# A graph layer on one core: where y's normalized rows are transposed, for 39 of 49 groups of edges

### What is the reference?

```python
h = jnp.maximum(_layernorm(x, axis=-1), 0.0)
# first layer: maximum of the messages of each destination
msg = jnp.concatenate([h[dst], h[src] - h[dst]], axis=-1) @ W + b
agg = jax.ops.segment_max(msg, dst, num_segments=N)
agg = jnp.where(jnp.isfinite(agg), agg, 0)
x = x + jax.nn.relu(agg)
h = jnp.maximum(_layernorm(x, axis=-1), 0.0)
# second layer: messages weighted by a softmax over all edges, and summed
row, col = (src, dst)
att_in = jnp.concatenate([(h @ W_node + b_node)[row], (h @ W_node + b_node)[col], edge_attr @ W_edge + b_edge], axis=-1)
alpha = jax.nn.softmax(att_in @ W_att + b_att, axis=0)
g = jax.nn.gelu(jnp.concatenate([h[row], h[col], edge_attr], axis=-1) @ W_m1 + b_m1)
g = jax.nn.gelu(g @ W_m2 + b_m2)
x = x + jnp.zeros_like(h).at[col].add(alpha * (g @ W_m3 + b_m3))
```

### What was edited?

In the first pass TensorE transposes the normalized rows of y of the groups 0 to 38 (TURNED = 49 - 9 - 1 = 39), ten groups behind the gathers, into one of the two banks that also take the transposed source rows; ScalarE copies the result back over the same segment of big. TensorE's transposes of gathered rows wait for that copy before they use the bank again. In the table pass VectorE's scan reads these 39 groups from big, and TensorE transposes only the other ten into bank 2 or 3.

```diff
@@ -252,6 +252,8 @@
         a_links_y = sem("a_links_y")
         b_links_y = sem("b_links_y")
         normed_y = sem("normed_y")
+        a_turned_y = sem("a_turned_y")
+        a_kept_y = sem("a_kept_y")
         s_idx_y = sem("s_idx_y")
         s_ones_row = sem("s_ones_row")
 
@@ -314,6 +316,7 @@
         PIECES = N // PIECE
         assert (N - PIECES * PIECE) % 16 == 0
         LATE = 9
+        TURNED = G - LATE - 1
         A_GATHERS = 2 * TPG * 16
         GATHERS = TPG * 16
         QUARTER = EP // 4
@@ -839,11 +842,16 @@
 
             def spread_b(n):
                 d, m = n % 2, mirrored(n)
-                over(dve, b_turned_y, n)
+                if m < TURNED:
+                    over(dve, a_kept_y, TURNED - 1)
+                    turned = segment(m)
+                else:
+                    over(dve, b_turned_y, n)
+                    turned = bank[2 + d]
                 over(dve, b_first, n - 2, 2)
                 over(dve, b_hd, n - 1)
                 dve.tensor_tensor_scan(hd[:, d, ::-1], flags[:, m * GE + 1:(m + 1) * GE + 1][:, ::-1],
-                                       bank[2 + d][:, ::-1], hd[:, 1 - d, 0:1], ALU.mult, ALU.max
+                                       turned[:, ::-1], hd[:, 1 - d, 0:1], ALU.mult, ALU.max
                                        ).then_inc(b_hd, 1)
 
             def stats_b(n):
@@ -965,8 +973,16 @@
                 d = n % 2
                 over(pe, a_normed, n)
                 over(pe, a_relu, n - 2)
+                over(pe, a_kept_y, min(n - LATE - 1, TURNED - 1))
                 turn(bank[d], lambda j: tile(xn, d, j))
                 turn(bank[2 + d], lambda j: tile(xn, d, TPG + j)).then_inc(a_turned, 1)
+
+            def turn_y_a(n):
+                m = n + LATE + 1
+                if n < TURNED:
+                    pe.wait_ge(normed_y, n + 1)
+                    over(pe, a_relu, m - 2)
+                    turn(bank[m % 2], lambda j: big[:, n * GE + j * P:n * GE + (j + 1) * P]).then_inc(a_turned_y, 1)
 
             def messages_a(n):
                 d = n % 2
@@ -989,12 +1005,14 @@
                 turn(maxima(n), lambda j: tile(run, d, j)).then_inc(a_back, 1)
 
             in_order(G, [(1, turn_a), (0, lambda n: keys_a(n, 0)), (2, messages_a), (0, lambda n: keys_a(n, 1)),
-                         (3, back_a)])
+                         (3, back_a), (LATE + 1, turn_y_a)])
 
             def turn_y_b(n):
                 d, m = n % 2, mirrored(n)
                 if n < LATE:
                     pe.wait_ge(normed_y, G - LATE + n + 1)
+                if m < TURNED:
+                    return
                 over(pe, b_hd, n - 2)
                 turn(bank[2 + d], lambda j: big[:, m * GE + j * P:m * GE + (j + 1) * P]).then_inc(b_turned_y, 1)
 
@@ -1132,11 +1150,16 @@
                     over(act, a_spilled, n, 16)
                     norm_y(n)
 
+            def keep_y_a(n):
+                if n < TURNED:
+                    over(act, a_turned_y, n)
+                    act.activation(segment(n), bank[(n + LATE + 1) % 2][:, :], ACT.Copy).then_inc(a_kept_y, 1)
+
             act.wait_ge(s_weights, 16)
             act.wait_ge(s_keys, 1)
             act.wait_ge(s_unsorted, 1)
             in_order(G, [(0, copy_a), (1, relu_a), (0, lambda n: signs_a(n, 0)), (2, bias_a),
-                         (0, lambda n: signs_a(n, 1)), (LATE, norm_y_a)])
+                         (0, lambda n: signs_a(n, 1)), (LATE, norm_y_a), (LATE + 1, keep_y_a)])
 
             def relu_b(n):
                 d = n % 2
```

### What does the profiler show before the change?

How to read it: one execution, slowest core, us unless ns; L and a number is a source line. 1 busy time by engine, 2 the same in 40 slices (tenths; PEclk the granted TensorE clock), 3 DMA queues, 4 the chain that set the end, 5 groups by cost and what they waited for, 6 DMA issues and landing times.

```text
span 1326.5 us, 13860 instructions
## 1 busy us (share of the span) xinstructions
PE 698.5 (53%) x3547; PEld 492.7 (37%) x3547; DVE 756.6 (57%) x2588; ACT 472.0 (36%) x1328; POOL 757.3 (57%) x796
## 2 busy tenths in 40 slices
PE   1144543454443544465238887786878554335430
PEld 0122322232232332243136766675766332223220
DVE  3247665677566775577855656555564644336431
ACT  1123353445444544365225333333335322112210
POOL 6566645666566665662445455545450666676665
PEclk9976766666676776677669899989899766578665
DMA  4633334454344343442213233333232222223221
GB/s 138 210 104 109 110 92 132 130 136 119 107 118 145 113 140 114 126 134 90 71 52 88 84 106 94 87 101 91 81 103 75 56 77 67 64 87 91 85 67 36
DMA packets 58343, 133.67 MB, mean 101 GB/s; under 512 B 17246, under 2 KB 18065, under 8 KB 57350
## 3 DMA queue, kind: packets, MB, share of 16 engines
q1 hardware_dynamic: 33030, 84.56, 20.6%
q0 software_dynamic: 25088, 47.56, 13.2%
q10 hardware_dynamic: 144, 0.63, 0.1%
HBM read 98.00 MB, written 64.16 MB: 122 GB/s over the span
## 4 chain that ended last, share of the span: by engine, by line
another core or an unknown queue 33%; issue 17%; PE 17%; DVE 16%; ACT 10%; POOL 3%; DMA 1%; POOLq 0%; DVEq 0%; ACTq 0%
PE bank L931 5%; DVE bst L631 3%; DVE xn L685 3%; ACT compared L1105 3%; ACT big L1125 3%; PE bank L1030 2%; PE bank L1018 2%; DVE run L726 2%; PE bank L1016 2%; PE bank L1017 2%; POOL out_dram L523 2%; DVE bank L904 2%; PE bank L979 1%; PE bank L980 1%
## 5 line engine op out<-in xcount | busy, mean ns | idle before, releaser
L455 POOL DMA_INDIRECT xs<-table,idx_y x196 | 185.0, 944 | 179.1 <-DVE xn L685 103.8
L455 POOL DMA_INDIRECT xs<-in_x_dram,idx_src x196 | 188.5, 962 | 168.4 <-DVE xn L685 79.3
L523 POOL DMA_INDIRECT out_dram<-aux,idx_out x196 | 192.6, 982 | 130.4 <-DVE aux L919 71.2
L931 PE MATMUL bank<-ident,xn 128*128 128x128 f32 x784 | 140.6, 324 | 173.3 <-DVE xn L685 71.2
L455 POOL DMA_INDIRECT xd<-in_x_dram,idx_dst x196 | 187.9, 959 | 59.7 <-issue 59.7
L931 PEld LDWEIGHTS bank<-ident,xn 128*128 128x128 f32 x784 | 115.8, 170 | 244.8 <-issue 109.2
L931 PE MATMUL bank<-ident,run 128*128 128x128 f32 x392 | 76.5, 329 | 154.3 <-DVE run L911 88.8
L979 PE MATMUL bank<-hs,wp 128*128 128x512 f32 x98 | 76.6, 873 | 153.7 <-remote 82.2
L845 DVE TENSOR_TENSOR_SCAN hd<-flags,hd,bank 128x512 f32<-128x512 uint8 x49 | 62.6, 1278 | 123.8 <-issue 122.0
L1105 ACT ACTIVATE compared<-bank,src_key 128x252 bf16<-128x252 f32 x196 | 91.9, 486 | 105.6 <-remote 99.0
L685 DVE TENSOR_SCALAR xn<-xs,mean,rstd 128x128 f32<-128x128 f32 x392 | 110.9, 362 | 30.0 <-remote 18.2
(11 more groups left out here) (132 smaller groups left out, 1526.0 us busy)
## 6 DMA issues: line engine op xcount, KB each, us to landing
out_dram<-in_x_dram SPq DMA_DIRECT2D x48, 512.0 KB
table<-xs SPq DMA_DIRECT2D x49, 256.0 KB
table<-big SPq DMA_DIRECT2D x49, 256.0 KB
xd<-table SPq DMA_DIRECT2D x49, 256.0 KB
aux<-in_src_dram SPq DMA_DIRECT2D x49, 200.0 KB
aux<-in_eaT_dram SPq DMA_DIRECT2D x49, 128.0 KB
xs<-in_x_dram,idx_src POOLq DMA_INDIRECT x196
xd<-in_x_dram,idx_dst POOLq DMA_INDIRECT x196
```

The costliest lines, as they stand in the source:

```text
L455: pool.indirect_dma_start(tile(buf, u, j), None, source, bass.IndirectOffsetOnAxis(ap=index[:, c:c + 1], axis=0)).then_inc(done[u], 16)
L523: pool.indirect_dma_start(out, bass.IndirectOffsetOnAxis(ap=idx_out[:, c:c + 1], axis=0), tile(aux, u, j), None, bounds_check=last_row, oo ...
L931: ins = pe.transpose(dest[:, j * P:(j + 1) * P], source(j), ident[:, :])
```

### How fast was the old version?

| what | us |
|---|---|
| median of 3 runs (1313.12 to 1335.15) | 1322.06 |
| the profiled execution's own time | 1328.15 |
| its span in the trace | 1326.5 |
| TensorE matmuls busy (PE) | 698.5 |
| TensorE weight loads busy (PEld) | 492.7 |
| VectorE busy (DVE) | 756.6 |
| ScalarE busy (ACT) | 472.0 |
| GpSimd busy (POOL) | 757.3 |

### What did the forecast say?

It took TensorE, the engine closest to full, and VectorE's handover to its transposes to bound the table pass. The sum was 1322 - 24.5 + 5 + 6 = 1308 us, 8 times in 10 between 1286 and 1332.

### Did it help?

Slower: a run takes 4.8% more time than it did.

The kernel after the change takes 1383.11 us (median of 10 runs, 1377.04 to 1402.08), beside 1325.74 us (1312.94 to 1343.02) for the kernel before in 10 runs: a ratio of 1.0482, 95% interval 1.0432 to 1.0532. The two ranges do not overlap. The profiled execution of after took 1379.09 us, its span is 1377.5 us.

A forecast was written before the change was run, and what follows sets the result against it.

The forecast's parts named there:

- The table pass was to give 24.5 us, less 5: Table pass: 39 groups without y's transposes save 39 x 0.63 = 24.5 us, less 5 us for TensorE's other waits.
- the removed work lies on the path both when TensorE sets it and when VectorE hands over to it: Table pass: y's transposes, 0.63 us a group, count towards the time whether TensorE paces it or VectorE hands over.
- TensorE's 79 us of 100: Table pass: TensorE was the engine closest to full, 78.59 of 100 us busy in one stretch.
- the 12 transposes in the chain: Table pass: the last-ending chain runs from VectorE's normalizing into 12 transposes, 1.53 us, a third of them y's.
- the 0.63 us: Table pass: TensorE's time for y's transposes per group, from 27.0 us for 43 groups.
- The scan only changes where it reads: Table pass: VectorE's scan was to change only where it reads; no cost was charged for it.
- The first pass was to cost 6 us: First pass: the returning transposes and ScalarE's copy were charged 0.15 us a group, 39 x 0.15 = 6 us.
- both have room: First pass: TensorE, busy 48.91, and ScalarE, busy 47.99 of 100 us, have room for the added work.
- 1.4 us in all, most absorbed: First pass: gathered rows' next transposes wait 0.63 + 0.61 us and handovers, estimated 1.4 us a group, mostly absorbed.
- The slow case: First pass: ScalarE's copy held by TensorE's round, 1.4 us in 39 groups, 55 us: 1357 us; slower-by-over-2% chance 0.11.

### Why was the prediction wrong?

It forecast 1308 us, from 1286 to 1332, and the kernel took 1383.11 us for 1325.74. Neither the gain in the table pass nor the small cost in the first pass held. The main cause of the slower time is the wait that the change adds to the first pass: TensorE may transpose the next gathered rows only after ScalarE's copy of y, and it stands idle for that 10 us each time.

**The table pass was to give 24.5 us, less 5.** It gave nothing. With the table pass's part of the change alone the kernel took 1323.73 us beside 1325.76 (ratio 1.0024, 0.9978 to 1.0070). The step that failed is "the removed work lies on the path both when TensorE sets it and when VectorE hands over to it". TensorE's 79 us of 100 and the 12 transposes in the chain were read as a bound. But in that pass the signals of TensorE's matmuls came up to 9.7 us after the ends that the profile gives them. With plain loads in place of GpSimd's gathers there, the same pass, transposes and all, ran at 5.03 us a group in place of 6.90, with no late signal. So what filled the 6.90 us was not TensorE's work, and taking 0.63 us of it away only lengthened its waits, from 41.4 to 65.6 us in 43 groups. The sum itself was also too high: from the start of one stage of four transposes to the next it is 0.44 us at the clock of 2.4 GHz, and the 0.63 us counts an end that overlaps the next start. In the pass without gathers, taking them out moved 5.03 to 4.80 us a group.

The Trainium skill, page "Perfetto Trace Analysis", section "Tensor Engine Instruction (MATMUL, LD_WEIGHTS)", says that the profiler estimates the end of a TensorE instruction and does not observe it. The traces here agree that such an end need not be what other engines see: beside gathers the signals come up to 22.3 us after it. With plain loads they come 0.01 us after it on average.

**"The scan only changes where it reads"** missed a side effect. In the table pass a gather takes 943 ns, beside a scan from the bank too. Of 49 gathers that overlap a scan from big, 28 were lengthened, to 1461 ns on average and 1923 at most. All 28 began 0.11 to 0.94 us into a scan, and ended 0.75 to 0.77 us after it. The others kept 940 to 947 ns; among them are all that were under way when the scan began. In 43 groups that is 14.5 us more for GpSimd. It is not seen to set the time: with the transposes gone and the scan still on PSUM, the gathers were back at 943 ns and the kernel stood at a ratio of 0.9978 (0.9930 to 1.0026). The Trainium skill, page "SBUF — State Buffer", section "SBUF: two separate sides", describes a port pair that a VectorE instruction with two inputs in SBUF locks against one of GpSimd that reads SBUF, for the whole of it, whichever starts first. The gathers' times agree with that in one direction: of the two forms of the scan only the one with both flags and y in SBUF holds gathers up. The other direction is not seen: 17 scans from big began while a gather was under way, and each took 1283 to 1286 ns, like most of the others.

**The first pass was to cost 6 us.** It ends 53 us later in the traces, at 697.0 for 643.6 us, with 13.42 us a group for 12.18, and this is the main cause of the result: TensorE now waits for ScalarE's copy before it transposes the next gathered rows, and ScalarE comes to that copy only after stages that need TensorE's signals, which are late while GpSimd gathers. With all of the added work done, but TensorE not waiting for the copy, the kernel took 1334.69 us (ratio to the kernel before 1.0055, 0.9997 to 1.0113); the wait and the copy's source add the other 48 us. With the wait alone, no transposes and a copy in place, it took 1364.15 us beside 1325.76 (ratio 1.0213, 1.0111 to 1.0316). In the trace of the change TensorE stands idle for it 180.1 us of 400, 10 us each time, while the transposes and the copy take 0.63 and 0.60 us.

The failed step is "both have room", followed by "1.4 us in all, most absorbed". Room in busy time says nothing of how late a handover is. The round trip takes 2.4 us on TensorE where the signals are in time, and there it is absorbed: with plain loads in the first pass the change costs 5 us, 1161.41 for 1156.32, in two runs each. Behind the gathers it takes 10 us. TensorE's start of a round is then tied to the end of the run of gathers, back-transposed maxima reach VectorE late, its normalizing ends late, and the next gathers wait for it: GpSimd's waits for normalizing ahead of the source gathers rose from 79.3 to 133.6 us in the first pass, about what was lost.

**The slow case named was 1357 us.** It put ScalarE's being held by TensorE's round at 1.4 us a group. ScalarE's wait for TensorE is nearly free (1334.69 us with it and without the way back, for 1325.76); the wait in the other direction costs. So the place was right, the direction wrong, and the size taken from busy times again. Its chance of 0.11 was too small: the page before puts 33% of the chain that ended last on "another core or an unknown queue", in a program on one core. That is a share whose cause the profile could not name, and it should have widened the range.

What stays open: why TensorE's signals are late beside GpSimd's gathers. The runs show that they are in time without them, in both passes; they do not show whether it is GpSimd's issuing, its queue's packets, their signals or the scattered rows (the plain loads read consecutive ones), nor whether the matmuls themselves end late or only their signals come late. VectorE's signals too were up to 9.5 us late against ends that are not TensorE's, so it is not a matter of TensorE's records alone. Nor do the runs part the late signals from GpSimd's own time: plain loads take both out of the ring of waits. Nor was a form of the change tried that gives y's transposes a bank of their own.

### What carries over to other kernels?

Before moving work into a pass where "there is room", list the waits that the new place adds, and price each by what that handover takes in the same stretch of the trace: from the producer's row to the consumer's start, not by the length of the work. A wait that closes a ring between two in-order engines can cost far more than the instruction between them: here some 48 us beside gathers and about 5 us beside plain loads, for the same copy of 0.6 us. And where TensorE's records end long before their consumers start, with no other input late, its busy share need not be the bound: here the TensorE time saved turned into waiting.

### What did the runs show of the hardware?

- While GpSimd issues indirect gathers, about half of TensorE's recorded semaphore updates come over 1 us behind the modelled ends (52% in the first pass, 42% in the table pass of the kernel before), up to 22.3 us. Many of these come in bunches 0.06 us apart, some 2 to 4 us after the last gather of a run, others in the middle of one. With plain loads from SyncE's queue none of 223 in the first pass and none of 277 in the table pass do. VectorE's updates are late less often in the first pass (18% of 359, up to 9.5 us) and not in the table pass; ScalarE's stay within 0.1 us.
- Gathers in place of plain loads, on rows of the same number and size, cost 163 us of 1319 in the first pass and 128 us (by the ratio) of 1367 in the table pass. GpSimd's time for them does not account for all of it: at 1.25 us from one to the next it is 10 us a group in the first pass and 5.0 us in the table pass, where the passes took 12.18 and 6.90 us a group with gathers and 8.82 and 5.03 us without.
- A scan with both inputs in SBUF holds up a gather that begins while it runs: 28 of them took 1461 ns on average and 1923 at most, in place of 943, and ended 0.75 to 0.77 us after the scan. A gather already under way was not held up and did not hold up the scan. With one input in PSUM the scan held up none.
